# A graph kernel: the column numbers of a compare in PSUM, and two PSUM banks in place of three for the steps' sums

## The diff under test

Bank 7 no longer takes sums. Before the loop of each attention pass VectorE copies the row of column numbers into bank 7, and the compare reads it there, in place of SBUF; its other operand and its output stay in SBUF. The sums go around banks 5 and 6.

```diff
-    sum_banks = (5, 6, 7)
+    sum_banks = (5, 6)
+    iota_ps = core.bank(7, P)
...
                 nc.vector.tensor_tensor(
-                    pick[:, q], core.iota_col[:].unsqueeze(1).to_broadcast([P, GS, P]),
+                    pick[:, q], iota_ps.unsqueeze(1).to_broadcast([P, GS, P]),
                     core.step_dst[:, cols(g, GS)].unsqueeze(2).to_broadcast([P, GS, P]), ALU.is_equal)\
                     .then_inc(pick_set, 1)
...
+            nc.vector.tensor_copy(iota_ps, core.iota_col[:])
             if attend:
                 nc.vector.memset(run_max, 0.0)
```

## What the kernel has to compute

```python
def gat_layer(x, W, a_l, a_r, b, src, dst, num_nodes):
    heads, d = a_l.shape
    z = (x @ W).reshape(num_nodes, heads, d)
    el = jnp.einsum('nhd,hd->nh', z, a_l)
    er = jnp.einsum('nhd,hd->nh', z, a_r)
    e = el[src] + er[dst]
    e = jnp.where(e > 0, e, NEG_SLOPE * e)
    m = jax.ops.segment_max(e, dst, num_segments=num_nodes)
    ex = jnp.exp(e - m[dst])
    s = jax.ops.segment_sum(ex, dst, num_segments=num_nodes)
    alpha = ex / s[dst]
    msg = z[src] * alpha[:, :, None]
    out = jax.ops.segment_sum(msg, dst, num_segments=num_nodes)
    return out + b[None, :, :]
h = gat_layer(node_feats, W1, al1, ar1, b1, src, dst, N)   # pass 1, 2 heads
h = jax.nn.relu(h.reshape(N, HEADS * HID))
out = gat_layer(h, W2, al2, ar2, b2, src, dst, N)          # pass 2, 1 head
```

## Where the time went without the edit

| | before |
|---|---|
| median of 3 runs | 5846.12 us (5836.57 to 5851.26) |
| profiled execution, its own time | 5846.38 us |
| its span in the trace | 5844.5 us |
| TensorE matmul, busy | 3680.1 us (63%) |
| VectorE, busy | 3894.2 us (67%) |
| ScalarE, busy | 2146.4 us (37%) |
| GpSimd, busy | 3711.0 us (63%) |
| compare of the attention passes (L920) | x220, mean 1225 ns |
| addition of a step's sum (L960) | x2640, mean 389 ns |
| gather call of the attention passes (L898) | x1760, mean 994 ns |

### Profiler output for the unedited kernel

One profiled execution on the slowest core, in us unless ns is written; L12 is line 12 of the kernel. 1 busy time (PEld: TensorE's weight loads), 2 busy tenths in 40 slices (PEclk: granted clock), 3 DMA queues, 4 the chain that ended last, 5 costly groups with the idle time before them and its releaser, 6 DMA issues. The chain is left out here.

```text
span 5844.5 us, 87770 instructions
## 1 busy us (share of the span) xinstructions
PE 3680.1 (63%) x18741; PEld 2628.5 (45%) x18741; DVE 3894.2 (67%) x10988; ACT 2146.4 (37%) x6996; POOL 3711.0 (63%) x3698
## 2 busy tenths in 40 slices
PE   1576766667567666764788365565556555555557
PEld 0355555545344444443447244444444444444445
DVE  5599999998577777777776555555544554555546
ACT  0299999998255555553222000000003000000004
POOL 1277777775277777775220577777773777777762
PEclk9889899998798999897889777777777777777779
DMA  1344444443244444444102333333333333333332
GB/s 46 103 122 127 124 123 127 127 125 92 89 127 127 128 128 128 128 128 123 30 8 91 116 99 98 99 99 99 99 98 94 99 98 99 99 99 99 99 89 91
DMA packets 285792, 602.45 MB, mean 103 GB/s; under 512 B 70408, under 2 KB 143686, under 8 KB 285719
## 3 DMA queue, kind: packets, MB, share of 16 engines
q0 software_dynamic: 169600, 465.75, 29.6%
q1 hardware_dynamic: 106038, 126.74, 6.9%
q10 hardware_dynamic: 10080, 9.18, 0.5%
HBM read 555.20 MB, written 46.19 MB: 103 GB/s over the span
## 5 line engine op out<-in xcount | busy, mean ns | idle before, releaser
L1830 POOL DMA_INDIRECT work<-rows_gin,gin_idx x1764 | 1802.6, 1022 | 849.8 <-issue 739.8
L898 POOL DMA_INDIRECT work<-rows_gat,idx_ring x1760 | 1749.0, 994 | 838.6 <-issue 446.7
L1911 PE MATMUL psum<-work,hot 128*128 128x256 f32 x3528 | 1270.4, 526 | 1030.0 <-DMA work<-rows_gin,gin_idx 743.1
L1859 DVE SCALAR_TENSOR_TENSOR arena<-arena,step_same,psum 128x256 f32 x1764 | 847.6, 480 | 1106.9 <-PE psum L1911 896.8
L1911 PEld LDWEIGHTS psum<-work,hot 128*128 128x128 f32 x3528 | 899.4, 269 | 1366.2 <-issue 754.7
L1100 PE MATMUL psum<-arena,hot 128*128 128x258 f32 (+1 forms) x3520 | 1068.0, 432 | 293.0 <-DVE arena L960 235.9
L960 DVE SCALAR_TENSOR_TENSOR arena<-arena,psum 128x129 f32 (+1 forms) x2640 | 952.4, 389 | 120.5 <-PE psum L1100 55.1
L1149 ACT ACTIVATE arena<-hot,arena 128x128 f32<-128x128 f32 x2640 | 793.9, 387 | 513.1 <-DVE arena L930 468.8
L1100 PEld LDWEIGHTS psum<-arena,hot 128*128 128x128 f32 x3520 | 650.1, 207 | 576.8 <-DVE arena L960 353.0
L1172 ACT ACTIVATE arena<-work,arena 128x129 f32<-128x129 f32 (+1 forms) x2640 | 891.9, 425 | 11.1
L1085 PE MATMUL psum<-ident,arena 128*128 128x128 f32 x2640 | 445.5, 316 | 392.7 <-DVE arena L974 252.3
(11 more groups left out here) (275 smaller groups left out, 3452.0 us busy)
## 6 DMA issues: line engine op xcount, KB each, us to landing
arena<-dl_rows SPq DMA_DIRECT2D x220, 256.0 KB, 3.6
work<-rows_gin,gin_idx POOLq DMA_INDIRECT x1764, 2.8
work<-rows_gat,idx_ring POOLq DMA_INDIRECT x1760
rows_gat<-work SPq DMA_DIRECT2D x49, 130.0 KB, 1.9
rows_gat<-work SPq DMA_DIRECT2D x49, 129.0 KB, 2.2
x_rows<-arena ACTq DMA_DIRECT2D x49, 128.0 KB, 2.3
work<-x_rows SPq DMA_DIRECT2D x49, 128.0 KB, 2.1
x_rows<-arena SPq DMA_DIRECT2D x49, 128.0 KB, 1.9
```

What stands on the lines that cost most here:

```text
L898: nc.gpsimd.indirect_dma_start(ring[:, c, j], None, table, bass.IndirectOffsetOnAxis(ap=idx_ring[:, c, j:j + 1], axis=0)).then_inc(rows_in ...
L1830: nc.gpsimd.indirect_dma_start(ring[:, c, j], None, table, bass.IndirectOffsetOnAxis(ap=idx_ring[:, c, j:j + 1], axis=0)).then_inc(rows_in ...
L1859: nc.vector.scalar_tensor_tensor(own, own, same[:, j:j + 1], sums(j), ALU.mult, ALU.add)\
L1911: nc.tensor.matmul(sums(j), pick[:, c % 2, j], ring[:, c, j], start=True, stop=True)\
```

## Measured

Slower: a run takes 1.3% more time than it did.

The changed kernel takes 5921.61 us (median of 4 runs, 5918.11 to 5927.12) against 5845.34 us before: a ratio of 1.0133, 95% interval 1.0115 to 1.0150. It is 76 us slower; 5864 us had been forecast.

The account below looks back on a forecast made before the run. Pass 2 was taken as bound by GpSimd's gather calls, pass 1 by the loop of VectorE and TensorE. From 5846 us, minus 37 in pass 2 plus 55 in pass 1 gave about 5864 us, range 5820 to 5898.

Parts of the forecast that it names:

- +55 - 37 = +18: Whole kernel: 55 us lost in pass 1 to the missing bank, 37 us gained in pass 2 from shorter gather calls.
- a compare with both operands in SBUF holds up the gather call that starts under it: Pass 2: the compare holds a path the call needs at its start; row in PSUM brings 987 to about 945 ns.
- The compare kept its length: Compare with the row in PSUM: its time should stay near 1.23 us.
- what that is worth in pass 2: Pass 2, bound by GpSimd: shorter gather calls save 0.34 us a group, 37 us in the pass.
- that pass 1 has nothing to gain from shorter calls: Pass 1: bound by VectorE and TensorE, with GpSimd waiting for ScalarE to free the ring, so shorter calls bring nothing.
- the handover in pass 1: Pass 1, two banks: the last addition of a group comes 0.4 to 0.6 us later; 0.5 taken, 55 us in 110 groups.
- VectorE's slack covers the rest there: Pass 2: VectorE's waits for gathered rows, 1.54 us each in 77 groups, absorb the change's other costs, leaving the 37 us gain.

## Looking back

### Why the prediction was wrong

The main cause of the outcome is the lost third bank, in two ways. With the bank taken away and nothing else changed, the kernel took 5947.05 us against 5840.23 us; with the row in PSUM and three banks kept, 5795.33 us. The first way is the longer handover between additions and matmuls. The second was not in the forecast: with two banks TensorE's granted clock, as a share of 2.4 GHz, is lower, a mean of 0.88 in pass 1 and 0.81 in pass 2, against 0.92 and 0.91 before. With the bank alone taken away it was 0.87 and 0.80, with the row alone in PSUM 0.93 and 0.91. With six transposes per group of eight steps added in TensorE's pauses, whose result nobody reads, the changed kernel ran at 0.98 and 0.95 and took 5842.27 us in place of 5921.61 us.

The same extra transposes in the kernel before (5828.37 us) give the split. Differences between pass times, each from the first compare of the pass to its last, in us:

| term | pass 1 | pass 2 | sum | forecast |
|---|---|---|---|---|
| both parts of the change, extra work in both kernels | 1207.7 - 1153.1 = +54.6 | 1102.6 - 1138.6 = -36.0 | +18.6 | +55 - 37 = +18 |
| taken back by the extra work, changed kernel | 1261.2 - 1207.7 = 53.5 | 1124.7 - 1102.6 = 22.1 | 75.6 | none |
| taken back by it, kernel before | 1171.0 - 1153.1 = 17.9 | 1133.5 - 1138.6 = -5.1 | 12.8 | none |
| the clock's share in the loss (row 2 less row 3) | +35.6 | +27.2 | +62.8 | 0 |
| the change as it is | +90.2 | -8.8 | +81.4 | +18 |

The split is an estimate. The extra work takes TensorE time in both kernels, and in pass 1 the kernel before with it is held by its own gather calls, so a higher clock gives little back there. Counted by groups instead (the middle 89 of pass 1), those at the full clock are 0.64 us longer after the change and all groups together 0.91 us: for 110 groups that is some 70 us for the handover and 30 us for the clock. The row in PSUM with three banks and the extra transposes, which would have these calls out of the way, was not run.

*Right: a compare with both operands in SBUF holds up the gather call that starts under it.* The call was forecast to fall from 987 to about 945 ns and fell to 952; one that starts during the compare takes 0.96 us, where one took 1.34 us. The compare kept its length, as forecast: 1224 ns in place of 1225 or 1226. The Trainium skill says, in "SBUF — State Buffer", section "Who interferes with whom", that a VectorE instruction with two inputs in SBUF contends with a GpSimd instruction that reads SBUF, and that one with at most one such input, outside the two-port modes, does not. These calls read their indices from SBUF, and the trace agrees.

*Right: what that is worth in pass 2, where eight gather calls set the length of a group.* The forecast was 37 us. With the row in PSUM and three banks it was 33 us, and 36 us between the two kernels with extra transposes.

*Probably wrong, on a small scale: that pass 1 has nothing to gain from shorter calls.* With the row in PSUM and three banks, pass 1 fell by 11 us, from 1171.0 to 1159.9 us, while its granted clock stayed almost the same (0.92 and 0.93). That is one profiled execution of each kernel; in the stages that no edit touches they differ by 6 us.

*Right in its mechanism, a little small in its size: the handover in pass 1.* Matmul pair, addition and semaphores around two banks were followed through one group to 0.4 to 0.6 us, and 0.5 us was taken, 55 us in the pass. Groups at the full clock went from 10.30 to 10.94 us on average, 0.64 us or some 70 us in 110 groups. That the two kernels with extra transposes differ by 54.6 us is partly luck: there the kernel before is held by its gather calls, at 10.47 us a group.

*The step that failed: "VectorE's slack covers the rest there", said of the lost bank in pass 2, and with it a sum that took every duration at the clock that the kernel before had.* The slack was 1.54 us a group, in which VectorE waited for gathered rows. At the full clock it did cover the bank: such groups took 9.2 us on average, less than the 10.0 us that eight gather calls need. But most groups did not run at the full clock. In the rows below TensorE does nothing from 2018.00 to 2019.60 us while it waits for a bank, then falls from its upper level (1.00, that is 2.4 GHz) to its lower one (0.50, 1.2 GHz), and stays there for over 6 us, through most of the group's sums. Stretches of 0.8 us in pass 2 of the changed kernel (stretch, length, busy us and instructions of TensorE matmul, weight load, VectorE, ScalarE, GpSimd, granted clock, DMA share, GB/s):

```profile
2017.20:2018.00 0.80, 0.69 (x4) 0.26 (x2) 0.80 (x2) 0.80 (x3) 0.64 (x1) 1.00 0.61 165
2018.00:2018.80 0.80, 0.00 (x0) 0.00 (x0) 0.80 (x3) 0.80 (x3) 0.65 (x1) 1.00 0.31 67
2018.80:2019.60 0.80, 0.00 (x0) 0.00 (x0) 0.80 (x4) 0.30 (x1) 0.49 (x2) 1.00 0.26 98
2019.60:2020.40 0.80, 0.73 (x3) 0.34 (x3) 0.75 (x4) 0.00 (x0) 0.76 (x1) 0.96 0.73 181
2020.40:2021.20 0.80, 0.80 (x2) 0.61 (x3) 0.56 (x2) 0.00 (x0) 0.54 (x1) 0.50 0.88 220
...
2026.00:2026.80 0.80, 0.80 (x6) 0.80 (x5) 0.57 (x2) 0.71 (x3) 0.63 (x1) 0.50 0.66 165
2026.80:2027.60 0.80, 0.80 (x6) 0.79 (x5) 0.80 (x2) 0.80 (x4) 0.67 (x1) 0.77 0.41 83
```

At the lower level eight matmul records take 4.03 us, where four take 1.14 us at the upper one, and each of these matmuls now stands between two additions. The two such groups shown in the profile after took 10.9 and 11.2 us. Of the middle 89 groups, 62 ran below the full clock, at 10.68 us on average; all 89 together came to 10.23 us, where with the row in PSUM and three banks they took 10.04 us, at the full clock and below it alike. So pass 2 gave 8.8 us in place of 33 to 36. Extra transposes at the start of that very pause raised the clock of pass 2 to 0.95 and brought it to 1102.6 us, 10.0 us a group. In pass 1 the clock's share is 35.6 us by the table. Without this term the sum would have been near: +18 us was forecast, and between the two kernels with extra transposes it is 18.6 us by the passes and 13.9 us by the medians of the whole kernels. So close a match is in part luck, for the reason given above.

The Trainium skill tells, in "TensorE: Matmul & The Clock Gate", section "A second HAM failure mode: psum-queue depth-cycling", of a kernel whose TensorE swung between its two clock levels because it paused between groups of matmuls while it cycled through PSUM banks. This trace agrees, with the 1.00 and 0.50 above; here a bank fewer made it worse.

*Open:* why the clock falls more often in pass 1. TensorE's longest pause there, ahead of the group's transposes, was no longer after the change (2.03 to 2.08 us in the groups looked at) than before (2.19 to 2.38 us); shorter pauses ahead of step 2's matmul (0.45 to 0.97 us) and of step 5's (0.35 us) were added. That work in its pauses keeps the clock up is shown in the kernel with two banks; which pause lets it fall was not tried.

### What to carry to other kernels

A PSUM bank that paces a loop between TensorE and VectorE is worth more than its handover: price the loop with two banks at both clock levels, and look at the granted clock group by group, since the mean over a pass hides that groups swing between 9.1 and 11.2 us. Before a bank is taken for a constant, look for unused columns in a bank whose accesses are already ordered against the constant's reader, here the bank of the lookup matmuls: there the same row in PSUM made the kernel 0.7% faster (5795.33 us) in place of 1.3% slower. When a floor is lowered, ask what stands right above it; here a slack of 1.54 us a group covered the lost bank at the full clock and not at the lower one.

### What the runs showed of the hardware that was not expected

- Work that nobody needs made a kernel faster: six extra transposes per group, 0.82 us together in the records at the full clock, brought the kernel with two banks from 5921.61 to 5842.27 us, because the granted clock rose from 0.81 to 0.95 in pass 2 and from 0.88 to 0.98 in pass 1.
- The same extra work in the kernel before did not raise the clock in pass 2 (0.91 without it, 0.88 with it). There it stood ahead of step 2's matmul, where with three banks TensorE has no bank to wait for; its pauses in pass 2 of that kernel lie ahead of step 3 (1.05 us in one group) and of step 7 (1.60 us). Whether work in those would raise the clock was not tried.
- A compare of 128x1024 takes the same time with one operand in PSUM as with both in SBUF, 1224 against 1226 ns; what changes is only what it does to GpSimd.
